# Routed feed-forward stage: the norms, gate, places and scatters of 14 of 16 units move into the causal attention ahead of it

## The diff under test

A class `Router` holds the tiles and the steps of norm, gate, ranking and scatter, by units of 256 tokens. Units 0 to 13 (INSIDE) take these steps as further entries of PLAN in the attention's periods; units 14 and 15 take them in `routed`. The tokens are split into five groups of units. Each group gets its places when its own tokens are counted: it first fills what the groups before left free in an expert's last tile of 256, then opens new tiles at the end of the table. So an expert's tiles are no longer contiguous, and a small table names the expert of each tile. The normalised rows live in a ring of six units. The moves of q go from GpSimd's queue to SP's. The weight pieces are scaled by ScalarE as they are rounded, and the shares of the two experts are computed inside the expert loop.

```diff
+GROUPS = [(0, 4), (4, 8), (8, 12), (12, 14), (14, 16)]
+INSIDE = 14
+HELD = 6
...
+    def stats(self, dve, u):
+        for t in range(2):
+            v = nc.vector.bn_stats(self.ST6[:, t, :], Y[:, 2 * u + t, :])
...
+    def normalise(self, act, u):
+        for t in range(2):
+            a = self.nc.scalar.activation(self.XN[:, t, :], self.g["Y"][:, 2 * u + t, :], ACT.Identity,
+                                          bias=self.NEG[:, t:t + 1], scale=self.RS[:, t:t + 1])
...
+    def split(self, pool, u):
+        pool.wait_ge(S["r_xn"].sem, S["r_xn"].at(u, 1))
+        if u >= HELD:
+            pool.wait_ge(self.g["scattered"][u % HELD], 64 * (u // HELD))
+        nc.gpsimd.tensor_copy(XS[:, :, 0:D], self.XN).then_inc(S["r_hi"].sem, 1)
+        nc.gpsimd.tensor_tensor(XS[:, :, D:2 * D], self.XN, XS[:, :, 0:D], SUB).then_inc(S["r_lo"].sem, 1)
...
+    def logits(self, pe, u, bank):
+        pe.wait_ge(S["r_Tc"].sem, S["r_Tc"].at(u, 1))
+        for t in range(2):
+            todo = [(x, y, kt) for kt in range(KT) for x, y in ((0, 0), (1, 0), (0, 1))]
+            for j, (x, y, kt) in enumerate(todo):
+                m = nc.tensor.matmul(bank[:, t * EXPERTS:(t + 1) * EXPERTS], self.xT[:, x, kt, t * P:t * P + P],
+                                     self.wg[:, y, kt, :], start=(j == 0), stop=(j == len(todo) - 1))
...
+    def choose(self, dve, n):      # 6 chained DVE instructions for each group
+    def ranks(self, pe, n, bank):  # one matmul for each tile of the group, and two more
+    def runs(self, dve, n):        # 14 DVE instructions, nearly all chained
+    def places(self, dve, n):      # 9 DVE instructions, ends in g["IX"]
...
+    def scatter(self, pool, u):
+        n = [k for k, (a, b) in enumerate(GROUPS) if a <= u < b][0]
+        pool.wait_ge(S["r_idx"].sem, S["r_idx"].at(n, 1))
+        for t in range(2 * u, 2 * u + 2):
+            for k in range(2):
+                self.nc.gpsimd.indirect_dma_start(g["slots"][:, :], bass.IndirectOffsetOnAxis(ap=g["IX"][:, k, t:t + 1], axis=0),
+                                                  self.XS[:, u % HELD, t % 2, :], None).then_inc(g["scattered"][u % HELD], 16)
+def late(u):
+    a, b = [q for q in GROUPS if q[0] <= u < q[1]][0]
+    return BATCH + b - 1 + 6 + u - a
...
+            put(0, "r_power", "m", 0)
+            put(2, "r_negate", "m", 0)
+            put(3, "r_stats", "n", 0)
+            put(4, "r_normalise", "m", 0)
+            put(6, "r_split", "m", 0)
+            put(12, "r_T", "m", 0)
+            put(15, "r_G", "m", 0)
+            put(1, "r_choose", "l", 0)
+            put(3, "r_rank", "l", 0)
+            put(5, "r_runs", "l", 0)
+            put(7, "r_places", "l", 0)
...
-    SHIFT = {"g": 2, "z": 1, "a": 0, "b": -1, "c": -2, "p": -3, "n": -4}
+    SHIFT = {"g": 2, "z": 1, "a": 0, "b": -1, "c": -2, "p": -3, "n": -4, "m": -5, "l": -6}
...
+                if router and k == 9:
+                    made += [("r_scatter", v, 0, None, None) for v in range(INSIDE) if late(v) == period]
...
-                    elif name == "k" and i == NB - 1:
+                    elif (name == "k" or (name == "q" and router)) and i == NB - 1:
...
+                for u in LATE:
+                    router.stats(dve, u)
+                    router.negate(dve, u)
+                for u in LATE:
+                    router.kept(dve, u, ps[:, 2 + u % 2, :])
+                router.choose(dve, LAST)
+                low(0)
+                router.ranked(dve, LAST, ps[:, 5, :])
+                router.runs(dve, LAST)
+                router.places(dve, LAST)
+                table()
+                for j in range(1, len(PIECES)):
+                    low(j)
```

More of the change, by code:

```diff
@@ L57, in signals @@
     return s
+ROUTED = ["r_stat", "r_var", "r_rstd", "r_neg", "r_xn", "r_hi", "r_lo", "r_T", "r_Tc", "r_g", "r_gc", "r_step", "r_exp",
+          "r_sel", "r_rank", "r_rc", "r_runs", "r_idx", "r_expin", "r_tab", "r_tabT", "r_col", "r_whi", "r_wlo", "r_wg", "r_iota",
+          "e_T", "e_Tc", "e_up", "e_hi", "e_lo", "e_down", "e_out", "e_y"]
+ROUTED_DMA = ["r_zero", "r_in", "e_in0", "e_in1", "e_in2", "e_kept0", "e_kept1", "e_kept2"]
+SLOT = 256
+EXPERTS = 8
+SLOT_TILES = 2 * TOK // SLOT + EXPERTS - 1
@@ L116, in attention @@
     M = g["m_moved"]
+    Q_MOVED = S["q_sent" if router else "q_moved"]
     M.begin(NMD)
@@ L198, in plan @@
                         continue
+                    if name[0:2] == "r_":
+                        v = unit[r] - BATCH
+                        if not 0 <= v < INSIDE:
+                            continue
+                        n = [k for k, q in enumerate(GROUPS) if q[0] <= v < q[1]][0]
+                        if r == "l" and v + 1 != GROUPS[n][1]:
+                            continue
+                        if name in MISC:
+                            b = 5 + turn % 3
+                            turn += 1
+                            made.append((name, v, n, b, free[b]))
+                            free[b] = evacuated(name, v, n)
+                        else:
+                            made.append((name, v, n, None, None))
+                        continue
                     if name == "gather" and unit[r] == 1:
@@ L372, in _ @@
                         move(sp, u, name)
-                        if mask:
+                        if mask and name == "k":
                             sp.wait_ge(S["mask_row"].sem, S["mask_row"].at(u, 1))
@@ L467, in _ @@
                             other_constants()
-                    elif name == "q" and i == NB - 1:
+                    elif name == "r_power":
+                        router.power(pool, u)
+                    elif name == "r_split":
+                        router.split(pool, u)
+                    elif name == "r_scatter":
+                        router.scatter(pool, u)
+                    elif name == "q" and i == NB - 1 and not router:
                         pool.wait_ge(S["q_hi"].sem, S["q_hi"].at(u, NB))
@@ L585, in _ @@
                             biases()
+                    elif name == "r_T":
+                        take(before)
+                        router.transposes(pe, u, misc)
+                    elif name == "r_G":
+                        take(before)
+                        router.logits(pe, u, misc)
+                    elif name == "r_rank":
+                        take(before)
+                        router.ranks(pe, i, misc)
                     elif name == "sst":
@@ L731, in _ @@
                             act.wait_ge(setup.sem, base + 5)
+                    elif name == "r_normalise":
+                        if u == 0:
+                            act.wait_ge(S["w_lo"].sem, S["w_lo"].at(nw * NP_ - 1, 1))
+                        router.normalise(act, u)
+                    elif name == "r_T":
+                        router.copied(act, u, misc)
                     elif name == "sst" and before is not None:
@@ L844, in _ @@
                         weights_low(u)
+                        if u and router:
+                            router.gate_weights(dve)
+                    elif name == "r_stats":
+                        dve.wait_ge(S["x_done"].sem, S["x_done"].at(u + BATCH, 1))
+                        router.stats(dve, u)
+                    elif name == "r_negate":
+                        router.negate(dve, u)
+                    elif name == "r_G":
+                        router.kept(dve, u, misc)
+                    elif name == "r_choose":
+                        router.choose(dve, i)
+                    elif name == "r_rank":
+                        router.ranked(dve, i, misc)
+                    elif name == "r_runs":
+                        router.runs(dve, i)
+                    elif name == "r_places":
+                        router.places(dve, i)
                     elif name == "sst" and u is not None:
@@ L1576, in ffn, with routed @@
             S["w_in%d" % r].base += 16 * len(range(r, NP, WRING))
[L1579 to L1588, removed]
+def routed(nc, g, S, cfg, router):
     E, F, FC, UT = EXPERTS, 512, 4, 4
-    UNITS = TILES // UT
     R3 = 3
     X, Y, ps, identb = g["X"], g["Y"], g["ps"], g["identb"]
-    loaded = g["loaded"]
     slots, results = g["slots"], g["results"]
     IX, WT = g["IX"], g["WT"]
-    for n, k in dict(r_stat=2, r_Tc=2, e_up=2, e_hi=2, e_lo=2).items():
+    G, RK, SL, AB, GA = router.G, router.RK, router.SL, router.AB, router.GA
+    LAST = len(GROUPS) - 1
+    LATE = range(INSIDE, BATCH)
+    for n, k in dict(r_stat=2, e_up=2, e_hi=2, e_lo=2).items():
         S[n].begin(k)
-    once = {n: S[n] for n in ("r_step", "r_exp", "r_sel", "r_acc", "r_rank", "r_idx", "r_tab", "r_wg", "r_iota")}
     PIECES = [("w1", n) for n in range(8)] + [("w2", n) for n in range(8)]
-    lbase = loaded.base
     def w_in(j):
@@ L1636, in routed @@
[L1636 to L1639, removed]
-        EI = sb("EI", [1, SLOT_TILES], I32)
[L1642 to L1650, removed]
```

(144 more changed lines are left out.)

347 lines of the change are left out of this document (216 added, 131 removed).

## The computation

```python
def moe_mlp(x, router_w, w1, w2):
    xf = x.reshape(-1, c)
    router_logits = xf @ router_w
    probs = jax.nn.softmax(router_logits.astype(jnp.float32), axis=-1)
    rw, sel = jax.lax.top_k(probs, K)            # K = 2 of E = 8
    rw = rw / rw.sum(axis=-1, keepdims=True)
    h = jax.nn.gelu(jnp.einsum('nc,ecf->enf', xf, w1e), approximate=False)
    y_all = jnp.einsum('enf,efc->nec', h, w2e)
    y_sel = jnp.take_along_axis(y_all, sel[:, :, None], axis=1)
    return (y_sel * rw[:, :, None]).sum(axis=1).reshape(b, t, c)
x = x + attention(layernorm(x, ln1_w), c_attn_w, c_proj_w)
x = x + moe_mlp(layernorm(x, ln2_w), router_w, w1, w2)
```

## The kernel as it stood

| what | value |
|---|---|
| time, median of 3 runs | 3365.53 us (3360.27 to 3366.8) |
| the profiled execution: its time, its span | 3357.51 us, 3355.8 us |
| PE busy, share of the span | 2799.6 us, 83% |
| DVE busy | 1982.4 us, 59% |
| ACT busy | 1652.1 us, 49% |
| POOL busy | 1209.8 us, 36% |

### One profiled run, no edit

The page is one execution under the profiler, slowest core; times in us unless marked ns, Lnnn a source line. Parts: engine busy times, 40 slices in busy tenths (PEclk is TensorE's granted clock), DMA queues, the critical chain, the costliest instruction groups (busy, mean ns, idle before and its releaser), DMA issues. The chain is left out here.

```text
span 3355.8 us, 69642 instructions
## 1 busy us (share of the span) xinstructions
PE 2799.6 (83%) x26046; PEld 1891.2 (56%) x26046; DVE 1982.4 (59%) x4509; ACT 1652.1 (49%) x3032; POOL 1209.8 (36%) x1343
## 2 busy tenths in 40 slices
PE   4998686888789999999879999996059958999993
PEld 2554454555346666666545556674049945766772
DVE  4887555888454444433368887776624345555547
ACT  2778333777444444444347776665235513333332
POOL 6662018886000000000255455551530055555513
PEclk8999796999799999999889999997579968999995
DMA  3332002222113000000022221210423333323301
GB/s 114 81 74 50 14 24 74 69 71 63 46 56 132 1 1 1 1 1 1 21 63 66 58 48 43 48 47 5 155 93 92 95 92 85 86 64 80 77 20 50
DMA packets 155524, 189.85 MB, mean 57 GB/s; under 512 B 25968, under 2 KB 124544, under 8 KB 155040
## 3 DMA queue, kind: packets, MB, share of 16 engines
q1 hardware_dynamic: 132160, 130.85, 13.7%
q0 software_dynamic: 23040, 54.56, 6.8%
HBM read 67.09 MB, written 41.42 MB: 32 GB/s over the span
## 5 line engine op out<-in xcount | busy, mean ns | idle before, releaser
L1560 DVE TENSOR_TENSOR f1H<-f1HF,f1H 128x512 bf16<-128x512 f32 x256 | 176.6, 692 | 398.2 <-ACT f1H L1400 398.2
L1333 PE MATMUL ps<-f1xT,f1w 128*128 128x512 bf16 x1536 | 378.5, 383 | 6.3 <-ACT f1H L1400 6.3
L1355 PE MATMUL ps<-f1w,f1H 128*128 128x256 bf16 x3072 | 378.1, 273 | 0.0
L1355 PEld LDWEIGHTS ps<-f1w,f1H 128*128 128x128 bf16 x3072 | 301.3, 98 | 90.1 <-issue 1.1
L1397 ACT ACTIVATE f1HF<-ps 128x512 f32<-128x512 f32 x256 | 152.8, 597 | 333.9 <-PE ps L1333 333.8
L740 ACT ACTIVATE a2PT<-ps 128x512 f32<-128x512 f32 (+1 forms) x512 | 255.8, 543 | 58.7 <-PE ps L578 37.3
L1333 PEld LDWEIGHTS ps<-f1xT,f1w 128*128 128x128 bf16 x1536 | 148.2, 98 | 151.0 <-issue 16.7
L1243 POOL TENSOR_TENSOR f1RS<-f1VE,neghalf 128x4 f32<-128x4 f32 x8 | 8.1, 1011 | 574.2 <-DVE f1VE L1543 574.2
L555 PE MATMUL ps<-a2KS,a2QS 49*128 49x256 bf16 (+1 forms) x1024 | 173.2, 263 | 45.3 <-DVE a2NM L858 20.2
L858 DVE TENSOR_REDUCE a1NM<-ps 128x2 f32<-128x512 f32 x256 | 165.8, 686 | 37.9 <-PE ps L555 36.0
L858 DVE TENSOR_REDUCE a0NM<-ps 128x2 f32<-128x512 f32 x256 | 165.5, 685 | 35.5 <-PE ps L555 34.9
(11 more groups left out here) (512 smaller groups left out, 7062.7 us busy)
## 6 DMA issues: line engine op xcount, KB each, us to landing
a2KS<-a2KH SPq DMA_DIRECT2D x192, 64.0 KB
a2QS<-a2QH POOLq DMA_DIRECT2D x192, 64.0 KB, 3.3
a4KS<-a4KH SPq DMA_DIRECT2D x96, 128.0 KB
a4QS<-a4QH POOLq DMA_DIRECT2D x96, 128.0 KB, 4.2
slots<-zeros SPq DMA_DIRECT2D x1, 9984.0 KB, 32.0
f2XS<-slots SPq DMA_DIRECT2D x39, 256.0 KB, 2.9
results<-f2XS SPq DMA_DIRECT2D x39, 256.0 KB, 2.1
f1WF<-in_f_w SPq DMA_DIRECT2D x32, 256.0 KB, 2.7
```

The source lines that it names most:

```text
L1333: m = nc.tensor.matmul(ps[:, (u * NCH + i) % 2, :], w1[:, x, kt, i * P:i * P + P], xT[:, half, y, kt, :], start=(j == 0), stop=(j == len(t ...
L1355: m = nc.tensor.matmul(out, H[:, (u * NCH + i) % HR, x, t * P:t * P + P], w2[:, y, i, :], start=first, stop=(f == YC - 1 and j == 2 and no ...
L1560: nc.vector.tensor_tensor(H[:, (u * NCH + i) % HR, 1, :], HF[:, (u * NCH + i) % 2, :], H[:, (u * NCH + i) % HR, 0, :], SUB).then_inc(S["h_ ...
```

## A guess before measuring

The prediction took the scatter-bound front, then the weights, and a 96% busy TensorE in the attention as bounds: 3365 us, less 90 at the front, plus 43 in the attention, gives 3318 us, range 3278 to 3358.

## Measured

New time over old: 0.9853, so faster.

The changed kernel takes 3313.76 us (median of 4 runs, 3307.8 to 3314.98) against 3365.64 us (4 runs): a ratio of 0.9853, 95% interval 0.9836 to 0.987, and 52 us less by the medians. Its profiled execution took 3314.98 us with a span of 3313.2 us; the two profiled executions lie 42.5 us apart, since that of before (3357.51 us) was shorter than each of its four runs. The traces therefore account for 42.6 us, and the other 9 us are spread between executions.

The account below looks back on a forecast made before the run.

Parts of the forecast that it names:

- The gain at the front: Between causal attention and first expert matmuls: a front of about 155 us shrinks by about 90 us, ending near 65 us.
- twelve weight pieces: In the front: twelve pieces must wait for a free buffer, about 2.5 us each, with 5 us for those already loaded.
- the late units' chain: In the front on VectorE: late units, the last group's choice and places come before most weight splits, about 28 us.
- the 12 of the forecast: In the front: the change leaves 12 scatters, or 13 us, of the 64 in a row.
- The weights end the front now: After the change the weights end the front, all pieces but one being split behind VectorE's late work, near 65 us.
- TensorE's added work: In the attention: eight transposes, 0.62 us, and gate products, 0.4 us, with breaks about 1.5 us a unit; 14 units, 21 us.
- the emptying pipeline: In the attention: the emptying pipeline grows by some 6 us.
- The groups' chains: In the attention: chained VectorE operations of four groups delay the row maxima, perhaps 4 us each, 16 us.
- The strongest way to a slower kernel: GpSimd reaches the next unit's norm too late; 14 periods grow by 7 us, 98 us, 3373 us; chance of slower 0.08.

## Afterwards

### Why the prediction was right, and where its terms were off

The forecast was 3318 us with a range of 3278 to 3358; 3313.76 us was measured. The main cause is the one forecast: between the causal attention and the first expert matmul the kernel before did norms, gate, ranking and then 64 scatters in a row while TensorE stood still, and the change moves most of that under the attention. This front, from the attention's last addition to the first expert matmul, took 163.1 us before and 72.2 us after, 90.9 us less; the attention itself (first to last addition) grew from 562.7 to 600.1 us. That the scatters ended the front is shown, not only read: with 12 of the 64 scatters and all else kept, the kernel before took 3308.9 us, 54 us less, its front shrank from 163.1 to 107.6 us, and its first expert transposes followed the last weight split by 1.1 us. The other 35 us, from 107.6 to 72.2 us, are read from traces alone: VectorE reaches its first weight split 72.6 us after the last addition before and 34.5 us after. Not all of that is work moved under the attention: the scaling of the weights (6.0 us of VectorE) and the experts' shares (3.8 us) left the front too, and the forecast gave them no term.

- **The gain at the front, forecast as 90 us: right, in part by luck, since its errors cancel.** The forecast put the front at 155 us before and 65 us after; between the landmarks it was 163.1 and 72.2 us. It let the front begin with the attention's end. In fact 17.5 us pass between the last addition and VectorE's first instruction of the routed stage: 8.2 us for the fourth group's choice and places, 9.3 us in which its last scatters are issued and the engines leave one stage for the next. Against that, twelve weight pieces at 2.5 us each were too dear: the last eleven took 21.7 us (2404.3 to 2426.0), 2.0 us each, and the late units' chain took 24.7 us, not 28. The scatters left for the routed stage were 16 and not the 12 of the forecast, which cost nothing, since the last of them was issued 19 us before the last split ended.
- **The weights end the front now: right.** With the splits of four pieces moved ahead of the last group's chain, the last split and the first expert matmul both came 6.3 us earlier after the last addition, though the last scatter came 3.4 us later.
- **TensorE's added work, forecast as 1.5 us a unit: right for the usual period, too dear in the sum.** Eight transposes took 0.62 us and the gate products 0.46 us; the usual period grew from 18.4 to 19.7 us, 1.3 us. The forecast had 21 us for 14 units and some 6 us for the emptying pipeline, 27 us together. With the chains of the four groups left out, the attention took 578.8 us, 16.1 us more than before.
- **The groups' chains, forecast as 4 us each: mis-sized.** A group is ranked and placed by some 29 short VectorE instructions, most waiting for the one before. The first two periods with such a chain took 28.4 and 28.7 us, 8.7 and 9.0 us more than their neighbours. With the chains of the four groups left out the kernel took 3289.0 us, 24.8 us less than the changed kernel and not the 16 us of the forecast. What the step missed is that the chain overfills VectorE for a period: it had 24.3 us of work there, 15.5 us in the next period, and a usual period lasts 19.7 us. The row maxima that release TensorE's next scores wait behind the chain, and TensorE, busy 2.03 of 4 us there, then fell to its lower clock (0.50 of full speed in 2172 to 2176 us) for a stretch. What the clock alone costs is not shown. This error and the one above point opposite ways: 43 us were forecast for the attention, and it grew by 37.4 us.
- **The strongest way to a slower kernel, GpSimd late with its work: real, and kept away by a part that the sum did not price.** The forecast named it with 7 us a period and gave the moves of q no term. With q issued by GpSimd again the changed kernel took 3334.8 us, 21 us more: TensorE waited nine times for GpSimd's splits, 12.7 us in all, because they stood in the queue behind six moves. With q moved to the SP queue and nothing else, the kernel before took the same time (ratio 1.0006, 0.9993 to 1.0019). So 21 of the 52 us need this part, though it gains nothing alone.

The Trainium skill, DMA: Bandwidth & Descriptors, section "SWDGE vs HWDGE vs iDMA", says that a transfer issued by GpSimd has its descriptors computed in software there, and one issued by SP in hardware. The trace agrees only in so far as six moves of q occupy GpSimd for 3.1 us; what is computed there no run shows. The same page, "Issuing engines are not separate DMA queues", calls the sequencer time that another issuing engine saves "usually small relative to the DMA itself". In the kernel before that holds (1.0006); in the changed kernel, where a split that TensorE waits for stands behind the moves, it was 21 us.

What stays open is the 8.2 us by which the first addition of the double attention (the cross-attention and the causal one in their common pipeline) comes later than before. Its first norm already starts 3.2 us later (1660.6 and 1657.4 us); the other 5.0 us arise while the pipeline fills. From first norm to first addition took 91.4 to 94.5 us in the three traces with q issued by GpSimd and 92.2 to 96.6 us in the four with q issued by SP. That would fit a q held back in SP's queue, but the ranges overlap, and no run isolates it. The 9 us between the profiled pair and the medians are not explained either.

### What to carry to other kernels

Before work is hidden under a stage, ask which in-order engine will carry it and who waits behind it: some 29 short chained VectorE instructions made a period 8.7 us longer in which TensorE would have been busy over 95% of the time, while matmuls put into TensorE's own stream (1.1 us a unit) cost 1.3 us. Look also at what stands ahead of the new work in the queue that gets it: moving that away can be worth nothing alone and 21 us in company. And when a queue that ends a stretch is shortened, look for what ends it next: here 52 fewer scatters let the last one go out 71 us earlier after the last addition and were worth 55 us, since the weights came next.

### What the runs showed of the hardware

In the changed kernel, a few microseconds of partial idleness inside a dense stage went ahead of a fall of TensorE's clock, though no single wait there was longer than 1.84 us: it was busy 5.92 of 8 us (2160 to 2168 us) and 2.03 of 4 us (2168 to 2172), and was granted 0.50 in the next 4 us and 0.71 in the 4 us after, so eight transposes that took 0.62 us elsewhere took 1.03 us there. With the groups' chains left out the clock was 1.00 from 2155 to 2195 us.

A row of scatters was limited by their issue on GpSimd. In the row of 64 of the kernel before, the 41 issued after VectorE's last weight split (2415.5 us) occupied GpSimd for 0.96 us each and followed each other at 1.27 us; the 23 before it took up to 1.95 us, 1.3 us in the mean. Why those were slower was not tested. In the changed kernel a scatter's data landed 2.4 us after its issue (median). With q moved by SP, TensorE waited for nothing of GpSimd's from 2075 to 2330 us, although four scatters a unit were issued there.
